# A two-layer graph kernel: a gather table in another row order, and the last chunk of layer 0 in two halves

## The chip, the cores and the metric

The kernel runs on one core of one Trainium2 chip. The metric is the time of one execution on the device in microseconds (us). Before the change it was measured three times: 4514.98, 4522.0 and 4522.93 us, median 4522.0 us. The names of the engines: PE is TensorE, DVE is VectorE, ACT is ScalarE, POOL is GpSimd, SP is SyncE, which here only issues DMAs. A partition is one of the 128 rows of on-chip memory.

## The reference

There are 12500 nodes with 256 features each, and 200000 edges, sorted by their destination node. Cut to what matters:

```python
# layer 0: attention in K = 4 heads of R = 16 numbers
ZU = einsum('nd,kdr->knr', Z, U)                   # 64 numbers per node
zs, zd = ZU[:, src, :], ZU[:, dst, :]
logits = (zs * zd).sum(-1) / sqrt(R)
exp_l = exp(logits - segment_max(logits, dst)[:, dst])
alpha = exp_l / (segment_sum(exp_l, dst)[:, dst] + 1e-16)
agg = segment_sum(alpha[..., None] * zs, dst)
# ... agg and Z through small dense matrices, relu
x = layernorm(x + layer0(x))
# layer 1: mean of the neighbours' rows, two dense matrices
agg = segment_sum(x[src], dst) / max(count, 1)
x = layernorm(x + relu(agg @ W_l.T + b_l + x @ W_r.T) + x)
```

The kernel sums over segments with scans: the edges lie in order of destination, and a running value is kept or restarted by a flag (`keep`) that says whether an edge has the same destination as the one before.

## The kernel before

**Layout.** The edges are dealt out as 128 partitions of 1564 consecutive edges. Layer 0 works them in 46 chunks of C = 34 columns. Chunk c is round i = c // 2, slot s = c % 2; each slot has its own buffers `zs[s]` (source rows), `zd[s]` (destination rows) and `row0[s]` (sums). The nodes are 98 blocks of 128, in NG = 14 groups of GB = 7 blocks (GN = 896 nodes).

**Start.** PE multiplies x by U (L701, L711), ACT copies the result to `zu` (L881), and SP stores each group to the table `zu_rows` in device memory (L391). There, node n is row n, so the seven blocks of one partition go to seven places of 256 bytes each. Meanwhile POOL fetches 98 times 128 pieces of the destination list (`found`, L582), from which DVE works out where each node's edges begin (L1130 to L1145), and ACT's queue writes 46 fills of zeros of 1088 KB each into the table `z_at_start` (L866), from `zero`, an area that lies where slot 1's `zs` will be. `src_i` holds the list of source nodes; ACT copies 34 columns of it at a time into `idx[s]`.

**POOL's order** is written out by hand (L580 to L613): the 98 fetches of `found`; a wait for the stores of `zu_rows`; 34 gathers of source rows for chunk 0 (`gather_zs`); a wait for the fills; 98 scatters of `zu` into `z_at_start`; one gather of `zcar0`; 34 gathers for chunk 1; then, for every later chunk, a wait until the slot's sums are done and its indices are there (`sums_done[s]`, `idx_ready[s]`), and 32 to 34 gathers. Each gather brings 128 rows of 256 bytes, one per partition. One or two columns of every second chunk are fetched by SP and ACT row by row (`zx`, `zx_act`, L435 and L931).

**SP** waits for the scatters and for `zcar0` (L419, L420), then per round loads `zd` for both slots (L441), handles a background group of x, and fetches 128 single rows for `zx`.

**DVE, one chunk** (L1204 to L1276): 64 scans spread the destination rows over the edges (L1220); a product with the gathered rows (L1229), which is where it waits for the gathers; a sum per head (L1231), running maxima (L1240), ACT's exponentials (L943, L946), weighting (L1255), and 64 scans for the sums (L1272). `sums_done` is then raised, ACT stores the chunk and copies the indices of the slot's next chunk (L955, L958).

**After the chunks** the carries between partitions are repaired (the "mend" steps, L1298 to L1347, L618 to L623), then the node stage of layer 0 runs: POOL gathers each node's sums (L635, 7 gathers per group), DVE scales them (L1363 to L1377), PE, ACT and DVE do the dense part and the layer norm (L798 to L824, L1387 to L1426). Eighteen matmuls without use (L832) run on PE just before. Layer 1 gathers rows of x with indices from `src_i` in the same way, and ends with its own node stage.

The order of each engine's instructions is that of the program text; no scheduler changes it.

## Time and profile before

| | |
|---|---|
| median of 3 runs | 4522.0 us |
| the profiled execution | 4529.45 us |
| its span in the trace | 4527.6 us |
| POOL busy | 3300.4 us, 73% |
| DVE busy | 2281.5 us, 50% |
| PE busy | 931.8 us, 21% |
| ACT busy | 785.6 us, 17% |

The profiled execution is one run of its own; between its span and its time lie 1.85 us outside the instructions. Busy time counts no waiting, and POOL's 0.3 us between two gathers are not in it. An engine of high busy share need not be the bound in every stage; which one is, is read from what each waits for. In a row of the timeline, the number in brackets is the idle time before the first instruction and what ended it; "issue" means that nothing in the profile was waited for.

### The profile page before, as it was taken

The numbers are of one execution on the slowest core, as the hardware profiler recorded it, in microseconds if no ns is written. First come the engines' busy times: TensorE is split into PE (matmuls) and PEld (weight loads), VectorE is DVE, ScalarE is ACT, GpSimd is POOL, SyncE is SP. The second block draws the span as 40 slices with busy tenths as digits, with TensorE's granted clock in tenths as the row PEclk, the third lists the DMA queues.
The fourth block names the chain that finished last, engine by engine and source line by source line (L and its number), as shares of the span: only waits on it lengthen the run. The fifth ranks groups of instructions, "written<-read, shape, count | busy, mean of one in ns | idle before, by whom it ended". The sixth has DMA issues, their size and how long they took to land. (4 is left out here: it accounts for less than half of the span.)

```text
span 4527.6 us, 46280 instructions
## 1 busy us (share of the span) xinstructions
PE 931.8 (21%) x3091; PEld 613.9 (14%) x3091; DVE 2281.5 (50%) x9502; ACT 785.6 (17%) x1441; POOL 3300.4 (73%) x3493
## 2 busy tenths in 40 slices
PE   7301112111112000000293221122222221112027
PEld 7301101001001000000151110011111111001025
DVE  2107656666566666566473444344344344334348
ACT  2001101001001000000052222222222222222125
POOL 6677777777777777777565777777777777777755
...
GB/s 349 316 27 123 87 132 97 97 122 97 98 122 96 109 81 89 81 81 138 70 269 161 223 206 213 241 240 241 240 228 214 229 213 207 219 240 232 256 219 322
DMA packets 347584, 795.44 MB, mean 176 GB/s; under 512 B 94902, under 2 KB 235419, under 8 KB 317796
## 3 DMA queue, kind: packets, MB, share of 16 engines
...
## 5 line engine op out<-in xcount | busy, mean ns | idle before, releaser
L575 POOL DMA_INDIRECT sb_big<-x,sb_idx x1549 | 1464.6, 946 | 502.8 <-issue 471.8
L575 POOL DMA_INDIRECT sb_big<-zu_rows,sb_idx x1531 | 1445.2, 944 | 478.4 <-issue 466.3
L1466 DVE SCALAR_TENSOR_TENSOR ps_V<-ps_V,sb_keepc,sb_big 128x256 f32<-128x256 f32 x1518 | 747.6, 493 | 132.7 <-ACT sb_big L1053 79.4
L1053 ACT COPY sb_big<-ps_V 128x1024 f32<-128x1024 f32 (+1 forms) x414 | 399.5, 966 | 1288.2 <-DVE ps_V L1466 1285.3
L762 PE MATMUL ps_T<-sb_ident,sb_xg 128*128 128x128 f32 x392 | 114.6, 390 | 2402.6 <-ACT sb_tileT L898 1225.0
L1466 DVE SCALAR_TENSOR_TENSOR ps_V<-ps_E,sb_keepc,sb_big 128x256 f32<-128x256 f32 x46 | 22.7, 492 | 1020.4 <-DMA sb_big<-x,sb_idx 981.0
L762 PEld LDWEIGHTS ps_T<-sb_ident,sb_xg 128*128 128x128 f32 x392 | 72.1, 201 | 2461.0 <-ACT sb_tileT L898 1236.2
L1272 DVE TENSOR_TENSOR_SCAN sb_big<-ps_E,sb_big 128x34 f32<-128x34 f32 x2944 | 355.3, 203 | 1.6
L1220 DVE TENSOR_TENSOR_SCAN ps_V<-ps_V,sb_big 128x34 f32<-128x34 f32 x2944 | 354.6, 206 | 0.0
L1229 DVE TENSOR_TENSOR sb_big<-ps_V,sb_big 128x2176 f32<-128x2176 f32 x46 | 111.4, 2421 | 351.3 <-DMA sb_big<-zu_rows,sb_idx 351.3
L575 POOL DMA_INDIRECT sb_hn<-rows,sb_nidx x196 | 189.5, 967 | 75.3 <-issue 53.6
L773 PE MATMUL ps_O<-sb_WT,sb_tileT 128*128 128x256 f32 x392 | 203.4, 674 | 0.0
L943 ACT ACTIVATE sb_ex_sb<-ps_E 128x136 f32<-128x136 f32 x46 | 13.0, 283 | 848.6 <-DVE ps_E L1250 848.6
L785 PE MATMUL ps_T<-sb_ident,sb_scratch 128*64 128x128 f32 x4 | 1.1, 421 | 771.5 <-DVE sb_scratch L1303 771.5
L1212 DVE COPY ps_V<-sb_keep 128x34 f32 (+1 forms) x46 | 9.4, 204 | 291.8 <-DMA sb_big<-z_at_start 276.1
L773 PE MATMUL ps_O<-sb_M,sb_tileT 128*128 128x256 f32 x392 | 133.7, 472 | 28.9 <-ACT sb_hn L904 26.3
L575 POOL DMA_INDIRECT sb_hn<-in_dst_dram,sb_frow_i x98 | 95.9, 978 | 49.6 <-issue 29.6
L1255 DVE TENSOR_TENSOR sb_big<-sb_big,ps_E 128x2176 f32<-128x2176 f32 x46 | 111.4, 2422 | 35.1 <-ACT ps_E L946 35.1
L773 PEld LDWEIGHTS ps_O<-sb_WT,sb_tileT 128*128 128x128 f32 x392 | 115.2, 324 | 81.3 <-ACT sb_tileT L898 45.5
L770 PE MATMUL ps_O<-sb_bias,sb_ones_row 1*128 1x256 f32 x196 | 119.4, 710 | 9.0 <-ACT sb_hn L904 6.5
L601 POOL DMA_INDIRECT z_at_start<-sb_big,sb_scat_i x98 | 95.0, 969 | 31.9 <-issue 31.9
L1231 DVE TENSOR_REDUCE sb_logit<-sb_big 128x136 f32<-128x2176 f32 x46 | 111.4, 2421 | 1.6
...
## 6 DMA issues: line engine op xcount, KB each, us to landing
rows<-sb_big SPq DMA_DIRECT2D x46, 3072.0 KB, 10.7
...
```

What stands on the lines that cost most here:

```text
L575: pool.indirect_dma_start(to, None, table, bass.IndirectOffsetOnAxis(ap=index.bitcast(U32), axis=0), **more).then_inc(done, 16)
L601: pool.indirect_dma_start(z_at_start, bass.IndirectOffsetOnAxis(ap=scat_i[:, b:b + 1].bitcast(U32), axis=0), zu[:, b, :], None).then_inc(z ...
L762: mm = pe.transpose(T[0][:, k * P:(k + 1) * P], xg[0][:, b, k * P:(k + 1) * P], ident[:, :])
L770: pe.matmul(o, ones_row[:, :], bias[:, :], start=True, stop=False)
L773: mm = pe.matmul(o, tileT[m % 2][:, k * P:(k + 1) * P], right_of[:, k, :], start=(layer == 0 and k == 0), stop=(k == KD - 1))
L1053: act.copy(slot1[s][:, cols, :], V0[:, first_word:first_word + width].rearrange("p (c f) -> p c f", f=D)).then_inc(col_copied, 1)
L1220: ins = dve.tensor_tensor_scan(zd_full[:, :, f], kp_ps, zd[s][:, :, f], 0.0, ALU.mult, ALU.add)
L1229: dve.tensor_tensor(zd[s], zd_full, zs[s], ALU.mult).then_inc(product_done, 1)
L1231: dve.tensor_reduce(logit[:, :, :].rearrange("p h c -> p c h"), zd[s].rearrange("p c (h r) -> p c h r", r=R), AX_X, ALU.add).then_inc(zd_u ...
L1255: dve.tensor_tensor(zs4, zs4, wide, ALU.mult).then_inc(weighted, 1)
L1272: ins = dve.tensor_tensor_scan(row0[s][:, :, f], ex[:, 0, f // R, :], zs[s][:, :, f], 0.0, ALU.mult, ALU.add)
L1466: dve.scalar_tensor_tensor(out=sums_at(j), in0=before, scalar=keepc[:, j:j + 1], in1=slot1[s][:, j, :], op0=ALU.mult, op1=ALU.add).then_in ...
```

## The change

It has two parts.

**Row order.** Each group of `zu_rows` is now stored partition by partition: node n = 896 g + 128 b + p lies in row 896 g + 7 p + b. A partition's seven blocks are then one run of 1792 bytes. The source list must follow: at the start DVE turns `src_i` into rows of the table (six operations over 1564 columns, and six over one column for `zcar0`'s index), and before layer 0's node stage it turns them back into nodes (nine operations), since layer 1 gathers by node. The multiples of `src_i` for layer 1's single-row fetches are computed before the list is mapped. The copy of the zeros' source has an area of its own, half as large and read twice by each fill. The gathers of chunk 1 stand directly behind those of chunk 0, ahead of the wait for the fills and of the scatters.

**Halves.** Chunk 45, the last of layer 0 (slot 1), is worked as columns 0 to 16 and then columns 17 to 33. The gathers of the first 17 columns count on a semaphore of their own (`found_rows[0]`, used again), so DVE may begin the first half when these have landed; ACT's exponentials and stores go by halves too.

```diff
@@ -327,6 +334,10 @@
             return blocks(dram, g, 0, GB)
 
 
+        def side_by_side(dram, g):
+            return dram[bass.ds(g * GN, GN), :].rearrange("(p b) f -> p b f", p=P)
+
         def node_groups_of(engine, body):
 
             for u in range(NX):
...
-                sp.dma_start(node_group(zu_rows, 2 * i + s), zu[:, bass.ds((2 * i + s) * GB, GB), :]
+                sp.dma_start(side_by_side(zu_rows, 2 * i + s), zu[:, bass.ds((2 * i + s) * GB, GB), :]
                              ).then_inc(zu_stored, 16)
 
...
+                    half = isinstance(pair, int) and pair == NPAIR and s == 1 and j < HC
+                    gather(zs[s][:, j, :], zu_rows, idx[s][:, j:j + 1], found_rows[0] if half else zs_gathered[s])
 
             pool.wait_ge(zu_stored, 16 * NG)
             gather_zs(0, 0, 0, 0)
+            gather_zs(0, 1, 0, 0)
 
             pool.wait_ge(nodes_known, 1)
             for q in range(NZ):
@@ -601,8 +614,8 @@
                 pool.indirect_dma_start(z_at_start, bass.IndirectOffsetOnAxis(ap=scat_i[:, b:b + 1].bitcast(U32), axis=0),
                                         zu[:, b, :], None).then_inc(z_scattered, 16)
 
-            gather(zcar0[:, :], zu_rows, dst_i[:, 1:2], zcar_loaded)
-            gather_zs(0, 1, 0, 0)
+            pool.wait_ge(rows_placed, 2)
+            gather(zcar0[:, :], zu_rows, zcar_i[:, 0:1], zcar_loaded)
 
             def later_rounds(i, pair, odd):
...
                 wait(act, zero_filled[q], 16 * k)
-                act.dma_start(z_flat[:, bass.ds((NZ * k + q) * C * F, C * F)], zero).then_inc(zero_filled[q], 16)
+                act.dma_start(z_flat[:, bass.ds((NZ * k + q) * C * F, C * F)].rearrange("p (a f) -> p a f", a=2),
+                              zero.unsqueeze(1).broadcast_to([P, 2, C * F // 2])).then_inc(zero_filled[q], 16)
 
...
             rounds(act, NG // 2, project)
-            act.wait_ge(edges_loaded, 16 * 6)
+            act.wait_ge(rows_placed, 2)
...
@@ -936,24 +950,28 @@
                 if odd == 0 and later:
                     act.wait_ge(act_fetched, 16 * P * pair)
                     act.copy(zs[1][:, C - 2, :], zx_act[:, :]).then_inc(zx_act_copied, 1)
-                for s in range(2):
-
-                    act.wait_ge(diff_done, 2 * (2 * i + s + 1))
-                    wait(act, weights_read, 2 * i + s)
-                    act.activation(ex_sb[:, :, :].rearrange("p h c -> p (h c)"), E0[:, H * C:2 * H * C], ACT.Exp,
+                for s, lo, hi in ((0, 0, C), (1, 0, HC), (1, HC, C)) if last else ((0, 0, C), (1, 0, C)):
+                    c = 2 * i + s + int(lo > 0)
+                    w = hi - lo
+
+                    act.wait_ge(diff_done, 2 * (c + 1))
...
+            for k, step, width in ((1, S1, D),):
+                last_cols = src_i[:, 0:NCH // step * step * C].rearrange("p (i c) -> p i c", c=step * C)[:, :, 2 * C - 1]
+                dve.tensor_scalar(row_bytes[k][:, :], last_cols, float(4 * width), None, ALU.mult
+                                  ).then_inc(rows_scaled, 1)
+            dve.wait_ge(rows_scaled, 1)
+
+            for row, blk, node_of in ((src_i[:, 0:COLS], block_i, src_i[:, 0:COLS]),
+                                      (zcar_i[:, :], zcar_b[:, :], dst_i[:, 1:2])):
+                done(dve.tensor_scalar(blk, node_of, P.bit_length() - 1, None, ALU.logical_shift_right))
+                done(dve.tensor_scalar(row, node_of, P - 1, None, ALU.bitwise_and))
+                done(dve.scalar_tensor_tensor(out=row, in0=row, scalar=float(GB), in1=blk, op0=ALU.mult, op1=ALU.add))
+                done(dve.tensor_scalar(blk, blk, float(NTH), None, ALU.mult))
+                done(dve.tensor_scalar(blk, blk, NTH_BITS, None, ALU.logical_shift_right))
+                dve.scalar_tensor_tensor(out=row, in0=blk, scalar=float(GN - GB), in1=row, op0=ALU.mult, op1=ALU.add
+                                         ).then_inc(rows_placed, 1)
+            dve.wait_ge(rows_placed, 2)
             done(dve.tensor_tensor(same, dst_i[:, 1:COLS + 1], dst_i[:, 2:COLS + 2], ALU.is_equal))
...
-            for k, step, width in ((0, 2, F), (1, S1, D)):
+            for k, step, width in ((0, 2, F),):
...
-                for s in range(2):
-                    c = 2 * i + s
-                    kp = keep[:, bass.ds(c * C, C)]
-                    kp0 = keep[:, bass.ds(c * C, 1)]
+                last = isinstance(pair, int) and pair == NPAIR
+                for s, lo, hi in ((0, 0, C), (1, 0, HC), (1, HC, C)) if last else ((0, 0, C), (1, 0, C)):
+                    c = 2 * i + s + int(lo > 0)
+                    done_of_slot = i + 1 + int(lo > 0)
+                    w = hi - lo
+                    kp = keep[:, bass.ds((2 * i + s) * C + lo, w)]
+                    kp0 = keep[:, bass.ds((2 * i + s) * C + lo, 1)]
 
...
+                        ins = dve.tensor_tensor_scan(zd_full[:, 0:w, f], kp_ps[:, 0:w], zd[s][:, lo:hi, f], 0.0, ALU.mult, ALU.add)
                     ins.then_inc(zd_filled, 1)
                     dve.wait_ge(zd_filled, c + 1)
-                    dve.tensor_copy(zcar, zd_full[:, C - 1, :]).then_inc(zcar_saved, 1)
-
-                    dve.wait_ge(zs_gathered[s], zs_landed(s, pair, odd))
-                    if s == 1:
+                    dve.tensor_copy(zcar, zd_full[:, w - 1, :]).then_inc(zcar_saved, 1)
+
+                    if last and s == 1 and lo == 0:
+                        dve.wait_ge(found_rows[0], 16 * (NB // 2) + 16 * HC)
+                    else:
+                        dve.wait_ge(zs_gathered[s], zs_landed(s, pair, odd) - (16 * HC if lo > 0 else 0))
+                    if s == 1 and hi == C:
                         wait(dve, zx_copied, i)
                         wait(dve, zx_act_copied, pair)
...
             first_indices(0)
+
+
+            nodes_of = src_i[:, 0:COLS]
+            high, low = (n.rearrange("p b f -> p (b f)")[:, 0:COLS].bitcast(I32) for n in normed)
+            done(dve.tensor_scalar(high, nodes_of, P.bit_length() - 1, None, ALU.logical_shift_right))
+            done(dve.tensor_scalar(high, high, float(NTH), None, ALU.mult))
+            done(dve.tensor_scalar(high, high, NTH_BITS, None, ALU.logical_shift_right))
+            done(dve.tensor_scalar(high, high, float(GN), None, ALU.mult))
+            done(dve.scalar_tensor_tensor(out=nodes_of, in0=high, scalar=-1.0, in1=nodes_of, op0=ALU.mult, op1=ALU.add))
+            done(dve.tensor_scalar(low, nodes_of, float(RTH), None, ALU.mult))
+            done(dve.tensor_scalar(low, low, RTH_BITS, None, ALU.logical_shift_right))
+            done(dve.scalar_tensor_tensor(out=nodes_of, in0=nodes_of, scalar=float(P), in1=high, op0=ALU.mult, op1=ALU.add))
+            done(dve.scalar_tensor_tensor(out=nodes_of, in0=low, scalar=float(1 - GN), in1=nodes_of, op0=ALU.mult, op1=ALU.add))
             scale(0, 0, 0)
 
```

POOL from the end of the `found` fetches to chunk 3, before (`sb_big<-zu_rows` are chunk gathers, `z_at_start` the scatters, `sb_zcar` is `zcar0`; the words in brackets are semaphores waited for):

```order
L575 DMA sb_big<-zu_rows,sb_idx 128x64 [waits zu_stored,idx_ready0]
L575 DMA sb_big<-zu_rows,sb_idx 128x64 x33
L601 DMA z_at_start<-sb_big,sb_scat_i 212736x64 [waits zero_filled2,zero_filled1,zero_filled3,zero_filled0,nodes_known]
L601 DMA z_at_start<-sb_big,sb_scat_i 212736x64 x97
L575 DMA sb_zcar<-zu_rows,sb_big 128x64
L575 DMA sb_big<-zu_rows,sb_idx 128x64 [waits idx_ready1]
L575 DMA sb_big<-zu_rows,sb_idx 128x64 x33
L575 DMA sb_big<-zu_rows,sb_idx 128x64 [waits idx_ready0,sums_done0]
L575 DMA sb_big<-zu_rows,sb_idx 128x64 x33
```

and now:

```order
L586 DMA sb_big<-zu_rows,sb_idx 128x64 [waits zu_stored,idx_ready0]
L586 DMA sb_big<-zu_rows,sb_idx 128x64 x33
L586 DMA sb_big<-zu_rows,sb_idx 128x64 [waits idx_ready1]
L586 DMA sb_big<-zu_rows,sb_idx 128x64 x33
L614 DMA z_at_start<-sb_big,sb_scat_i 212736x64 [waits zero_filled2,zero_filled1,zero_filled3,zero_filled0,nodes_known]
L614 DMA z_at_start<-sb_big,sb_scat_i 212736x64 x97
L586 DMA sb_zcar<-zu_rows,sb_zcar_i 128x64 [waits rows_placed]
L586 DMA sb_big<-zu_rows,sb_idx 128x64 [waits idx_ready0,sums_done0]
L586 DMA sb_big<-zu_rows,sb_idx 128x64 x33
```

The 34 gathers that waited only for `idx_ready1` moved from behind the scatters to ahead of them. Directly behind `zcar0`'s gather now stand the gathers of chunk 2, which wait for `sums_done0`, that is, for DVE's last scan of chunk 0.

DVE at the beginning of layer 0's last chunk, before:

```order
L1212 COPY ps_V<-sb_keep 128x34 [waits zcar_saved,zd_loaded1]
L1213 SCALAR_TENSOR_TENSOR sb_big<-ps_V,sb_keep,sb_big 128x64
L1215 TENSOR_SCALAR ps_V<-sb_keep 128x34
L1216 COPY sb_mx<-sb_mx 128x4
L1220 SCALAR_TENSOR_TENSOR ps_V<-ps_V,sb_big 128x34 [waits kp_copied,zd_begun]
L1220 SCALAR_TENSOR_TENSOR ps_V<-ps_V,sb_big 128x34 x63
L1223 COPY ps_V<-ps_V 128x64 [waits zd_filled]
L1229 TENSOR_TENSOR sb_big<-ps_V,sb_big 128x2176 [waits zx_act_copied,zx_copied,zs_gathered1]
L1231 TENSOR_REDUCE sb_logit<-sb_big 128x34x4 [waits product_done]
```

and now (between the end of the first half and the second half's product the same rows stand again, with the wait for `zs_gathered1` at the product):

```order
L1250 COPY ps_V<-sb_keep 128x17 [waits zcar_saved,zd_loaded1]
L1251 SCALAR_TENSOR_TENSOR sb_big<-ps_V,sb_keep,sb_big 128x64
L1253 TENSOR_SCALAR ps_V<-sb_keep 128x17
L1255 COPY sb_mx<-sb_mx 128x4
L1261 SCALAR_TENSOR_TENSOR ps_V<-ps_V,sb_big 128x17 [waits kp_copied,zd_begun]
L1261 SCALAR_TENSOR_TENSOR ps_V<-ps_V,sb_big 128x17 x63
L1264 COPY ps_V<-ps_V 128x64 [waits zd_filled]
L1273 TENSOR_TENSOR sb_big<-ps_V,sb_big 128x1088 [waits found_rows0]
L1275 TENSOR_REDUCE sb_logit<-sb_big 128x17x4 [waits product_done]
```

The same steps are there over 17 columns, and the first product waits for `found_rows0`. The 64 scans of L1220 and the 64 of L1272 now stand there twice each.

DVE at the start of layer 0's node stage, before:

```order
L1347 COPY sb_scratch<-sb_scratch 128x4
L1353 COPY sb_nidx<-sb_last_i 128x7 [waits mend_dve]
L1353 COPY sb_nidx<-sb_last_i 128x7
L1358 COPY sb_nidx<-sb_last_i 128x7 [waits n_gathered0_0]
L1365 TENSOR_SCALAR sb_rec<-sb_hn 128x28
```

and now:

```order
L1397 COPY sb_nidx<-sb_last_i 128x7 [waits mend_dve]
L1397 COPY sb_nidx<-sb_last_i 128x7
L1478 TENSOR_SCALAR sb_big<-sb_src_i 128x1564
L1479 TENSOR_SCALAR sb_big<-sb_big 128x1564 [waits dve_step]
L1480 TENSOR_SCALAR sb_big<-sb_big 128x1564 [waits dve_step]
L1481 TENSOR_SCALAR sb_big<-sb_big 128x1564 [waits dve_step]
L1482 SCALAR_TENSOR_TENSOR sb_src_i<-sb_big,sb_src_i 128x1564 [waits dve_step]
L1483 TENSOR_SCALAR sb_big<-sb_src_i 128x1564 [waits dve_step]
L1484 TENSOR_SCALAR sb_big<-sb_big 128x1564 [waits dve_step]
L1485 SCALAR_TENSOR_TENSOR sb_src_i<-sb_src_i,sb_big 128x1564 [waits dve_step]
L1486 SCALAR_TENSOR_TENSOR sb_src_i<-sb_big,sb_src_i 128x1564 [waits dve_step]
L1402 COPY sb_nidx<-sb_last_i 128x7 [waits n_gathered0_0,dve_step]
```

Nine operations over 1564 columns stand between the first copies of indices and the wait for the first group's gathers.

## Rows read from the trace of the kernel before

**Rows 1.** Instruction groups, layer 0's gathers: xcount | busy, mean ns | idle before

```profile
L575 POOL DMA_INDIRECT sb_big<-zu_rows,sb_idx x1531 | 1445.2, 944 | 478.4 <-issue 466.3 <-DMA zu_rows<-sb_big 11.9 <-ACT sb_idx L958 0.3
```

**Rows 2.** Waits of POOL over the span: total, times, longest us

```profile
POOL sb_hn L575 <- DVE sb_big L1374: 12.9, 5, 5.7
...
POOL sb_big L575 <- DMA zu_rows<-sb_big: 11.9, 1, 11.9
```

**Rows 3.** Timeline of POOL: start us, us, engine, line, operation [idle before]

```profile
152.71 0.94 POOL L575 DMA_INDIRECT sb_hn<-in_dst_dram,sb_frow_i  x1 [0.30 <-issue]
...
165.51 0.94 POOL L575 DMA_INDIRECT sb_big<-zu_rows,sb_idx  x1 [11.86 <-DMA zu_rows<-sb_big]
...
208.20 1.01 POOL L601 DMA_INDIRECT z_at_start<-sb_big,sb_scat_i  x1 [0.30 <-issue]
...
335.12 0.97 POOL L575 DMA_INDIRECT sb_zcar<-zu_rows,sb_big  x1 [0.30 <-issue]
...
377.59 0.94 POOL L575 DMA_INDIRECT sb_big<-zu_rows,sb_idx  x1 [0.31 <-issue]
...
462.49 0.94 POOL L575 DMA_INDIRECT sb_big<-zu_rows,sb_idx  x1 [0.30 <-issue]
```

**Rows 4.** Timeline of SyncE's queue, the table's last stores and second state loads

```profile
130.18 20.60 SPq L391 DMA_DIRECT2D zu_rows<-sb_big  x4
...
413.66 1.29 SPq L441 DMA_DIRECT2D sb_big<-z_at_start  x2
...
496.22 2.29 SPq L441 DMA_DIRECT2D sb_big<-z_at_start  x2
```

**Rows 5.** Timeline of ACT, index copies that free POOL

```profile
369.86 0.22 ACT L958 COPY sb_idx<-sb_src_i 128x34 int32<-128x34 int32 x1 [11.34 <-DVE sb_big L1272]
...
446.24 0.22 ACT L958 COPY sb_idx<-sb_src_i 128x34 int32<-128x34 int32 x1 [11.34 <-DVE sb_big L1272]
```

**Rows 6.** Windows: us, busy PE, PEld, DVE, ACT, POOL, PEclk, DMA share, GB/s

```profile
200.00:210.00 10.00, 0.00 (x0) 0.00 (x0) 0.00 (x0) 0.00 (x0) 7.56 (x9) 0.50 0.61 226
2310.00:2320.00 10.00, 10.00 (x20) 4.87 (x19) 7.86 (x29) 3.33 (x9) 7.57 (x9) 0.50 0.93 299
```

**Rows 7.** Timeline of POOL, gathers that took longer than 0.94 us

```profile
28.23 2.43 POOL L575 DMA_INDIRECT sb_hn<-in_dst_dram,sb_frow_i  x1 [20.05 <-DVE sb_frow_i L1108]
...
194.23 1.19 POOL L575 DMA_INDIRECT sb_big<-zu_rows,sb_idx  x1 [0.30 <-issue]
```

**Rows 8.** Timeline of DVE, wide operations beside those gathers

```profile
29.56 0.97 DVE L1113 CAST sb_big<-sb_big 128x1564 f32<-128x1564 int32 x1
...
32.26 1.79 DVE L1115 SCALAR_TENSOR_TENSOR sb_big<-sb_big 128x1564 f32<-128x1564 f32 x1
...
194.18 0.43 DVE L1157 TENSOR_SCALAR sb_M<-sb_M 128x512 f32<-128x512 f32 x1
```

**Rows 9.** Timeline of DVE, layer 0's last chunk and its repair

```profile
2185.47 0.19 DVE L1212 COPY ps_V<-sb_keep 128x34 f32<-128x34 f32 x1
...
2206.85 2.42 DVE L1229 TENSOR_TENSOR sb_big<-ps_V,sb_big 128x2176 f32<-128x2176 f32 x1 [12.95 <-DMA sb_big<-zu_rows,sb_idx]
...
2217.54 7.71 DVE L1272 TENSOR_TENSOR_SCAN sb_big<-ps_E,sb_big 128x34 f32<-128x34 f32 x64
...
2225.28 0.20 DVE L1276 COPY sb_scar<-sb_big 128x68 f32<-128x68 f32 x1
...
2229.84 0.42 DVE L1321 TENSOR_TENSOR_SCAN sb_scratch<-sb_scratch 64x128 f32<-64x128 f32 x1
...
2230.18 0.39 DVE L1323 TENSOR_TENSOR_SCAN sb_scratch<-sb_scratch 64x128 f32<-64x128 f32 x1
```

**Rows 10.** Timeline of POOL, DVE and PE, start of layer 0's node stage

```profile
2239.72 0.97 POOL L575 DMA_INDIRECT sb_hn<-rows,sb_nidx  x1 [2.09 <-DMA rows<-sb_scratch,sb_end_i]
...
2249.59 0.17 DVE L1358 COPY sb_nidx<-sb_last_i 128x7 int32<-128x7 int32 x1 [13.56 <-DMA sb_hn<-rows,sb_nidx]
...
2256.77 0.38 PE L809 MATMUL ps_T<-sb_ident,sb_big 128*64 128x128 f32 x2
```

More of the change, by code:

```diff
@@ L81, in gnn_kernel @@
     NZ = 4
+    NTH, NTH_BITS = 147, 10
+    RTH, RTH_BITS = 9363, 16
+    HC = C // 2
     NX = 4
     assert FP * FQ == NF and FQ * FW <= C * F and CA % GC == 0 and NGC % 2 == 1 and C % GC == 2 and NG * GB == NB and NG % NX == 2 and NCH % 4 == 2 and NCH % S1 == 1 and NCH % 2 == 0 and NG < NCH // S1 and 0 < ELAST <= COLS and NF * FW == E
-    assert E <= EP and D == 2 * P
+    assert E <= EP and D == 2 * P and all(b * NTH >> NTH_BITS == b // GB for b in range(NB))
+    assert all(r * RTH >> RTH_BITS == r // GB for r in range(GN)) and GN * RTH < 1 << 24
     zu_rows = nc.dram_tensor("zu_rows", (NP, F), F32, kind="Internal").ap()
```

76 lines of the change are left out of this document (42 added, 34 removed).

## The prediction

> **What bounds the kernel now.** The page shows POOL busy 73% of the span, so I asked first what POOL waits for. In layer 0's chunks the answer is nothing: 1531 gathers of source rows took 1445.2 us, and of the 478.4 us of idle time before them 466.3 are the pause between one gather and the next; the rest is one wait of 11.9 us for the stores of `zu_rows` and 0.3 us for an index [rows 1]. A gather is therefore 0.944 + 0.30 = 1.25 us of POOL's time, and from 165.51 us to the end of layer 0's gathers the stage is as long as POOL's list. Whatever makes POOL stand still there is paid in full; whatever DVE, ACT or DMA gain there is worth nothing, with two exceptions: the chain behind POOL's last gather (DVE's last chunk, the repair), and the places where POOL waits for them.
>
> Then the timeline of POOL at the start [rows 3], in which the reader is to see five marks: the last `found` fetch ends at 152.71 + 0.94 = 153.65; chunk 0's gathers begin at 165.51; the scatters run from 208.20; `zcar0` is gathered at 335.12; chunk 1's gathers end with the row at 377.59, so chunk 2's begin at 378.84. They do not wait: DVE had finished chunk 0 and ACT had copied the indices at 369.86 + 0.22 = 370.08 [rows 5]. The gathers of chunk 1 cover DVE's first chunk.
>
> **Term 1, the stores of the table.** Store by store, 896 pieces of 256 bytes become 128 of 1792 bytes. SP issued the last ones by 130.18 + 20.60 = 150.78 [rows 4], and POOL was released at 165.5, 14.7 us later. This wait is 11.86 us, of which 0.30 is the usual pause: at most 11.56 us can go, and it can't shrink below the moment POOL is free. The other bound is no gain at all, for no row shows a store in large pieces among the fills. I take the last store to land within the 3.2 us that POOL needs anyway after 150.78, since a seventh of the pieces must get through the queues; then the start is set by POOL: 153.95. What is late next is POOL itself.
>
> POOL is, however, slowed by what DVE does beside it. DVE's mapping at the start is four single-source and two two-source operations over 1564 columns. The nearest rows have 0.97 us for a single-source one and 1.79 us for a two-source one, together 4 x 0.97 + 2 x 1.79 = 7.5 us [rows 8]; at 1.79 each it is 10.7 us. DVE is free between about 38 and 98 us and ACT's and POOL's waits for the mapped list come at 150 and later, so the DVE time is hidden. But the operations run while POOL fetches `found`. A gather beside a 0.43 us single-source operation took 1.19 us instead of 0.94 [rows 7, 8], that is 0.25 us lost, or 0.58 per us; the gather at 28.23, beside the cast and its neighbours, took 2.43 us. Bounds: nothing, and all 10.7 us. I take 0.58 x 3.9 = 2.2 us for the single-source ones, 0.8 for the others: 3 us. Chunk 0's gathers then begin at 153.95 + 3 = 157.0 instead of 165.5: **-8.5 us** (from -11.6 to 0).
>
> By the Trainium skill's page GPSIMD Engine Reference, section Specifications, POOL shares its way into on-chip memory with DVE, and contends with DVE instructions in a two-port mode or with two inputs in that memory. The rows at 194.23 and 194.18 show part of it (0.25 us for 0.43), not a full stop; a full stop is rival A.
>
> **Term 2, the order of the gathers.** Chunk 1's 34 gathers (34 x 1.25 = 42.5 us) move from behind `zcar0` to ahead of the scatters. POOL's total is unchanged by that, and they no longer lie beside DVE's first chunk. Chunk 2's gathers use the slot that chunk 0 frees. Chunk 0 needs the scatters and `zcar0` (SP waits for both before it loads `zd`), and from the start of `zcar0`'s gather to the copied indices the trace has 370.08 - 335.12 = 34.96 us [rows 3, 5], plus 0.3 to the next gather: 35.3. Before, `zcar0` and chunk 1's gathers filled 378.84 - 335.12 = 43.7 us. The shift of chunk 2's gathers is thus -8.5 (term 1) + 42.5 (moved ahead) + 35.3 - 43.7 = +25.6 us; the order alone costs 42.5 + 35.3 - 43.7 = **+34.1 us**. POOL will stand still for 35.3 - 1.3 = 34 us between `zcar0`'s gather and chunk 2's. No later place gives it back, as POOL never waits for anything in later chunks [rows 1].
>
> What the new order buys is that POOL would not meet the fills: DMA was still 61% busy in 200 to 210 us [rows 6], and POOL came to the scatters at 208.20 without a wait. In the old order, 8.5 us earlier, it would have met their end and lost a few us. In the new one it comes at 157.0 + 85 = 242 and waits for nothing. This is already in the sum, since I added no wait.
>
> Does the delay disturb more? SP's chain begins after `zcar0`, which now comes at 335.12 - 8.5 + 42.5 = 369.1, 34.0 us later, while POOL is 25.6 later: SP lags by 8.4 us more behind POOL. Its second loads of `zd` were at 413.66 and its third at 496.22, a period of 82.6 us, against POOL's (34 + 33) x 1.25 = 84 and (34 + 32) x 1.25 = 82.5: the lag stays. Chunk 2's indices were ready at 446.24 + 0.22 = 446.5 and POOL needed them at 462.49 [rows 3, 5], 16 us of slack; 7.6 remain. So nothing more is added (if the cover went, rival C).
>
> **Term 3, the last chunk in halves.** Before, the chain from the last landed gather to the end of the chunk is 2225.48 - 2206.85 = 18.6 us [rows 9]. A wide scan is not proportional: 34 columns cost 7.71 / 64 = 0.120 us each, 128 columns 2230.18 - 2229.84 = 0.34 us from one start to the next [rows 9], so 2.34 ns a column and 0.04 us fixed, and 17 columns come to 0.08 us, 64 of them to 5.1 us. The rest of the 18.6 us, 10.9, is products, a sum, maxima and exponentials; half of the columns take about 6.8 by the same split into fixed and per-column parts. A half is 11.9 us behind its product. First half: its 17 gathers have landed 15 x 1.25 = 18.7 us before 2206.85; DVE begins at 2185.47, so product at 2185.47 + 0.45 + 5.1 + 0.2 = 2191.2, end 2203.1. Second half: its own 5.75 us of preparation, product at 2208.8 (later than 2206.85, so the gathers no longer decide), end 2220.7. Gain 2225.5 - 2220.7 = **-4.8 us**. Bounds: with scans exactly halved, 10.7 us behind 2206.85, -7.9; with scans as dear as now, each half has 7.7 twice, +5.6. I take the fitted value.
>
> **Term 4, mapping back.** Nine operations, 6 x 0.97 + 3 x 1.79 = 11.2 us, at most 9 x 1.79 = 16.1. DVE was idle 13.56 us there, to 2249.59, and PE took up the dense part at 2256.77 [rows 10], behind its matmuls without use; the scaled sums come 1.5 us after DVE's wait ends. Even 16.1 is covered for PE. POOL's gathers begin at 2239.72, 3.7 us after DVE is free, so about 7.5 us of the mapping slows them; at the rate above 3 us, in a stage where POOL leads at first and later waits 12.9 us for DVE [rows 2]. Bounds 0 and 7.5; I take **+1.5 us**.
>
> **Sum.** -8.5 + 34.1 - 4.8 + 1.5 = +22.3 us. Against the profiled execution's own 4529.45 us that is 4551.8. It lies 7.45 us above the median of the runs, 4522.0, which is one execution's scatter; from the median the time is 4544.3.
>
> **Rivals.**
> A. DVE's mapping stops POOL altogether. For it: the gather at 28.23 lost 1.5 us, more than the cast beside it lasts. Against it: 0.25 us for 0.43. Price: chunk 0 starts at 153.95 + 7.5 = 161.5, term 1 is -4, term 4 about +6: +31.3, 4553 us. Chance 0.12.
> B. Halving does not pay, since small instructions cost as much as wide ones: +5.6 instead of -4.8, 4555 us. Against it is the 128-column scan. Chance 0.08.
> C. SP becomes the bound: its lag uses up the 16 us, by 8.4 and some more in rounds with background work. At most another 8.4 us: 4553. Chance 0.05.
> D. The node stage runs at another granted clock. It fell to 0.50 at 2310 to 2320 [rows 6], with PE busy throughout, and POOL's 12.9 us of waiting there come of it. If the clock holds, they go: 4531. Chance 0.08.
> E. The other side: the standstill is taken up downstream. SP and not POOL would set the pace of the early rounds, for DVE waits there for `zd`; the 34.1 us would then only eat slack, and -8.5 - 4.8 + 1.5 = -11.8 gives 4510 us. It decides as soon as less than 12 us of the standstill are exposed. Against it: POOL's waits in rows 1, which total 12.2 us. Chance 0.04.
> F. Half of both, within 9 us of before: 0.03.
>
> **Chances.** The forecast has 0.60; its own range is 4536 to 4552. With A to D the range is 4531 to 4558; E and what lies beyond are left out. 0.2% (9 us) is about what a measurement of this kernel tells from no change. Slower: forecast, A, B, C and D, 0.93, less a little of D: 0.92. Same 0.04, faster 0.04.
>
> **What would show it.** POOL's first gather of `zu_rows` near 157, with a wait under 1 us for the stores; a wait of about 34 us at chunk 2's first gather, ended by ACT's index copy; none at the scatters; the 17-column scans at 0.08 us; DVE's last chunk ending about 14 us behind the last landed gather instead of 18.6; `found` fetches 3 us longer in sum. It is wrong if POOL's standstill before chunk 2 is much under 34 us, or if POOL waits again in later chunks.

## The result, and the profile after

| | median us | runs | ratio to before, 95% interval |
|---|---|---|---|
| before | 4522.8 | 6 | |
| after | 4549.75 (4542.98 to 4555.68) | 6 | 1.006 [1.0046, 1.0074] |

The changed kernel is 26.9 us slower. 4544 was forecast, inside 4531 to 4558, and slower with 0.92. The profiled execution of after took 4543.07 us (span 4541.3), among the shorter of its six; that of before 4529.45. The two profiles therefore lie only 13.6 us apart, and the first thing to find out was which stretch hides the other 13 us.

The forecast named marks on POOL's timeline; here they are in the kernel after, to be read beside [rows 3, 7, 10]. The columns are those of rows 3.

```profile
27.30 2.43 POOL L586 DMA_INDIRECT sb_hn<-in_dst_dram,sb_frow_i  x1 [20.27 <-DVE sb_frow_i L1126]
...
32.14 2.53 POOL L586 DMA_INDIRECT sb_hn<-in_dst_dram,sb_frow_i  x1 [0.30 <-issue]
...
38.50 2.54 POOL L586 DMA_INDIRECT sb_hn<-in_dst_dram,sb_frow_i  x1 [0.30 <-issue]
41.34 1.52 POOL L586 DMA_INDIRECT sb_hn<-in_dst_dram,sb_frow_i  x1 [0.31 <-issue]
...
156.87 0.94 POOL L586 DMA_INDIRECT sb_big<-zu_rows,sb_idx  x1 [0.30 <-issue]
...
242.53 1.01 POOL L614 DMA_INDIRECT z_at_start<-sb_big,sb_scat_i  x1 [0.30 <-issue]
...
369.44 0.98 POOL L586 DMA_INDIRECT sb_zcar<-zu_rows,sb_zcar_i  x1 [0.30 <-issue]
...
405.29 0.96 POOL L586 DMA_INDIRECT sb_big<-zu_rows,sb_idx  x1 [34.87 <-ACT sb_idx L976]
...
490.19 0.95 POOL L586 DMA_INDIRECT sb_big<-zu_rows,sb_idx  x1 [0.30 <-issue]
...
2231.11 0.94 POOL L586 DMA_INDIRECT sb_big<-zu_rows,sb_idx  x1 [0.30 <-issue]
...
2264.17 2.79 POOL L586 DMA_INDIRECT sb_hn<-rows,sb_nidx  x1 [2.07 <-DMA rows<-sb_scratch,sb_end_i]
2267.26 1.40 POOL L586 DMA_INDIRECT sb_hn<-rows,sb_nidx  x1 [0.30 <-issue]
2268.97 1.52 POOL L586 DMA_INDIRECT sb_hn<-rows,sb_nidx  x1 [0.30 <-issue]
2270.79 1.51 POOL L586 DMA_INDIRECT sb_hn<-rows,sb_nidx  x1 [0.30 <-issue]
...
2419.15 0.94 POOL L586 DMA_INDIRECT sb_big<-x,sb_idx  x1 [27.40 <-DMA x<-sb_big]
```

Read it as a column of starts and subtract those of before. Chunk 0's gathers begin 8.6 us earlier and without a wait; the scatters begin at 242.53, without a wait too; `zcar0` comes 34.3 us later; chunk 2's gathers begin at 405.29 instead of 378.84, behind 34.87 us in which POOL stands still. From there to the start of layer 0's last gather it takes 1825.8 us, before 1825.7 (2204.51 less 378.84): nothing of the 26.5 us is given back in 45 chunks. The node stage's gathers begin at 2264.17 instead of 2239.72, **24.45 us later**. But layer 1's first gather of `x` comes only 14.8 us later (before, it began at 2404.36). So the missing 10 us lie in the node stage between the two.

ACT's index copies and SyncE's loads of `zd`, beside [rows 4, 5], in this order of views:

```profile
404.19 0.22 ACT L976 COPY sb_idx<-sb_src_i 128x34 int32<-128x34 int32 x1 [11.35 <-DVE sb_big L1316]
...
479.82 0.22 ACT L976 COPY sb_idx<-sb_src_i 128x34 int32<-128x34 int32 x1 [11.35 <-DVE sb_big L1316]
```

```profile
447.47 1.29 SPq L452 DMA_DIRECT2D sb_big<-z_at_start  x2
```

Both are 33.6 to 34.3 us later than before. POOL meets the next copied index at 490.19 with 490.19 - 480.04 = 10.1 us to spare, of 16.0 before. The waits of POOL (in total, times, longest us) say the same for the whole span:

```profile
POOL sb_big L586 <- ACT sb_idx L976: 35.8, 4, 34.9
...
POOL sb_hn L586 <- DVE sb_big L1418: 0.6, 2, 0.3
```

One wait of 34.9 and three that come to 0.9 us together. The second row is the node stage's wait for DVE, 12.9 us in [rows 2]. The windows show why it went. Columns as in [rows 6]; first after, then the same 140 us of before:

```profile
200.00:210.00 10.00, 0.00 (x0) 0.00 (x0) 0.00 (x0) 0.00 (x0) 7.55 (x8) 0.50 0.79 295
210.00:250.00 40.00, 0.00 (x0) 0.00 (x0) 0.00 (x0) 0.00 (x0) 30.41 (x32) 0.50 0.14 26
...
2264.00:2404.00 140.00, 135.47 (x465) 71.30 (x464) 105.53 (x349) 68.09 (x158) 96.96 (x98) 0.93 0.73 230
```

```profile
2240.00:2380.00 140.00, 138.23 (x430) 72.22 (x428) 91.75 (x319) 63.34 (x146) 92.40 (x98) 0.83 0.71 223
```

TensorE's granted clock, counted from the start of the node gathers, was 0.93 over 140 us in this execution and 0.83 in that of before, and the PE finished 465 matmuls in it instead of 430. That is what rival D describes, and it happened in the profiled execution of after; whether the change is its cause is taken up behind the experiments. The first two windows bear on the fills: they are done by 210, 32 us before POOL comes to the scatters.

DVE's last chunk, beside [rows 9], and the mapping back:

```profile
2212.59 5.71 DVE L1261 TENSOR_TENSOR_SCAN ps_V<-ps_V,sb_big 128x17 f32<-128x17 f32 x64
...
2218.47 1.28 DVE L1273 TENSOR_TENSOR sb_big<-ps_V,sb_big 128x1088 f32<-128x1088 f32 x1
...
2230.88 0.20 DVE L1320 COPY sb_scar<-sb_big 128x68 f32<-128x68 f32 x1
...
2237.26 1.28 DVE L1273 TENSOR_TENSOR sb_big<-ps_V,sb_big 128x1088 f32<-128x1088 f32 x1
...
2243.89 5.80 DVE L1316 TENSOR_TENSOR_SCAN sb_big<-ps_E,sb_big 128x17 f32<-128x17 f32 x64
2249.72 0.20 DVE L1320 COPY sb_scar<-sb_big 128x68 f32<-128x68 f32 x1
...
2264.04 1.79 DVE L1482 SCALAR_TENSOR_TENSOR sb_src_i<-sb_big,sb_src_i 128x1564 int32<-128x1564 int32 x1
2265.86 0.97 DVE L1483 TENSOR_SCALAR sb_big<-sb_src_i 128x1564 int32<-128x1564 int32 x1
...
2267.88 1.79 DVE L1485 SCALAR_TENSOR_TENSOR sb_src_i<-sb_src_i,sb_big 128x1564 int32<-128x1564 int32 x1
2269.70 1.79 DVE L1486 SCALAR_TENSOR_TENSOR sb_src_i<-sb_big,sb_src_i 128x1564 int32<-128x1564 int32 x1
```

Neither product waits: the gathers do not decide here, DVE's own list does. The chunk ends at 2249.92, 17.9 us behind the end of POOL's last gather (2232.05); before it was 20.0 (2225.48 less 2205.45). Counted as the prediction does, from the landing of that gather (1.4 us later before, and taken as the same here), that is about 16.5 instead of 18.6, where 14 was forecast. The halves are worth 2.2 us, not 4.8. The mapping ends at 2271.49, and the four node gathers that begin under it last 2.79, 1.40, 1.52 and 1.51 us.

Two more rows of DVE, from the start of the kernel, stand beside POOL's fetches at 38.50 and 41.34:

```profile
38.43 1.79 DVE L1149 TENSOR_TENSOR sb_big<-sb_big 128x1564 f32<-128x1564 int32 x1
40.26 1.79 DVE L1150 SCALAR_TENSOR_TENSOR sb_big<-sb_big 128x1564 f32<-128x1564 f32 x1
```

The fetch at 38.50 begins 0.07 us into the first of them and ends at 41.04, 0.82 us after the end of that operation (40.22); the one at 41.34 ends at 42.86, 0.81 us after the end of the second (42.05). The node gathers at 2267.26, 2268.97 and 2270.79 end 0.81 or 0.82 us after the DVE operations under which they began (2267.85, 2269.67, 2271.49). This is used under rival A.

### The profile page after: what moved, and what is told of

It reads as the page before. It is cut to its first block and busy times, and to the rows that moved or that the text cites. A ratio compares the mean times of both kernels' runs of the same rounds, so it can differ in the third digit from the quotient of the medians.

```text
span 4541.3 us, 46461 instructions
## 1 busy us (share of the span) xinstructions
PE 914.5 (20%) x3091; PEld 603.9 (13%) x3091; DVE 2309.5 (51%) x9672; ACT 785.9 (17%) x1442; POOL 3307.0 (73%) x3493
## 3 DMA queue, kind: packets, MB, share of 16 engines
q14 instruction: 340, 2.79, 0.2%
## 5 line engine op out<-in xcount | busy, mean ns | idle before, releaser
L1316 DVE TENSOR_TENSOR_SCAN sb_big<-ps_E,sb_big 128x34 f32<-128x34 f32 (+1 forms) x3008 | 359.1, 204 | 1.6
L1261 DVE TENSOR_TENSOR_SCAN ps_V<-ps_V,sb_big 128x34 f32<-128x34 f32 (+1 forms) x3008 | 358.4, 220 | 0.0
L1273 DVE TENSOR_TENSOR sb_big<-ps_V,sb_big 128x2176 f32<-128x2176 f32 (+1 forms) x47 | 111.5, 2373 | 218.4 <-DMA sb_big<-zu_rows,sb_idx 218.4
L1250 DVE COPY ps_V<-sb_keep 128x34 f32 (+2 forms) x47 | 9.4, 199 | 402.8 <-DMA sb_big<-z_at_start 395.8
L959 ACT ACTIVATE sb_ex_sb<-ps_E 128x136 f32<-128x136 f32 (+1 forms) x47 | 13.2, 282 | 774.8 <-DVE ps_E L1294 774.4
L586 POOL DMA_INDIRECT sb_hn<-in_dst_dram,sb_frow_i x98 | 99.7, 1017 | 49.8 <-issue 29.6
L1299 DVE TENSOR_TENSOR sb_big<-sb_big,ps_E 128x2176 f32<-128x2176 f32 (+1 forms) x47 | 111.5, 2373 | 37.0 <-ACT ps_E L963 37.0
L1275 DVE TENSOR_REDUCE sb_logit<-sb_big 128x136 f32<-128x2176 f32 (+1 forms) x47 | 111.6, 2373 | 1.6
## 6 DMA issues: line engine op xcount, KB each, us to landing
rows<-sb_big SPq DMA_DIRECT2D x46, 1280.0 KB, 13.6
```

The source lines that it names most:

```text
L586: pool.indirect_dma_start(to, None, table, bass.IndirectOffsetOnAxis(ap=index.bitcast(U32), axis=0), **more).then_inc(done, 16)
L1261: ins = dve.tensor_tensor_scan(zd_full[:, 0:w, f], kp_ps[:, 0:w], zd[s][:, lo:hi, f], 0.0, ALU.mult, ALU.add)
L1273: dve.tensor_tensor(zd[s][:, lo:hi, :], zd_full[:, 0:w, :], zs[s][:, lo:hi, :], ALU.mult).then_inc(product_done, 1)
L1275: dve.tensor_reduce(logit[:, :, 0:w].rearrange("p h c -> p c h"), zd[s][:, lo:hi, :].rearrange("p c (h r) -> p c h r", r=R), AX_X, ALU.add ...
L1299: dve.tensor_tensor(zs4, zs4, wide, ALU.mult).then_inc(weighted, 1)
L1316: ins = dve.tensor_tensor_scan(row0[s][:, lo:hi, f], ex[:, 0, f // R, 0:w], zs[s][:, lo:hi, f], 0.0, ALU.mult, ALU.add)
```

## The experiments

The theory of the experiments is that POOL's list is the stage; the standstill before chunk 2 is exposed in full, and the rest are small terms. The rival is that the time comes from the other edits (the mapping, the halves) or from the node stage's clock, which alone differed by 10 us between the two profiles. Experiments 1 to 4 are set against 19 runs of the kernel before with a median of 4520.16 us, 5 to 7 against 23 with 4523.67 us.

**1. The order undone.** The kernel after with chunk 1's gathers back in their place:

```diff
             gather_zs(0, 0, 0, 0)
-            gather_zs(0, 1, 0, 0)
...
             gather(zcar0[:, :], zu_rows, zcar_i[:, 0:1], zcar_loaded)
+            gather_zs(0, 1, 0, 0)
```

> The changed kernel with one thing undone: chunk 1's 34 gathers stand again behind zcar0's gather. Theory (POOL's list decides, and the moved gathers exposed DVE's first chunk): POOL's 34.9 us wait before chunk 2 is gone; chunk 0's gathers still begin near 156.9, POOL comes to the scatters near 199.6 and waits 5 to 10 us for the fills; chunk 2's gathers begin 0 to 5 us before the old 378.8; the whole 4518 to 4526 us, against 4549.75 with the change. Rival (the mapping on DVE and the two halves cost the time, the order little): above 4540 us, with a wait of POOL in the later chunks or a longer tail.

Measured: 4522.28 us (10 runs), ratio 1.0002 [0.9991, 1.0013]. Its timeline of POOL:

```profile
206.39 1.01 POOL L613 DMA_INDIRECT z_at_start<-sb_big,sb_scat_i  x1 [7.34 <-issue]
...
333.28 0.97 POOL L586 DMA_INDIRECT sb_zcar<-zu_rows,sb_zcar_i  x1 [0.30 <-issue]
334.56 0.96 POOL L586 DMA_INDIRECT sb_big<-zu_rows,sb_idx  x1 [0.30 <-issue]
...
2235.78 2.79 POOL L586 DMA_INDIRECT sb_hn<-rows,sb_nidx  x1 [2.06 <-DMA rows<-sb_scratch,sb_end_i]
```

That is inside the 4518 to 4526 us expected. The order alone is worth 27.5 us if the medians are subtracted (4549.75 less 4522.28), 24.8 us if each is first set against its own runs of before (26.9 less 2.1), and 28.4 us at the start of the node gathers. The standstill before chunk 2 is gone; in its place POOL is idle for 7.34 us before the scatters, of which 0.3 is the usual pause. The row calls it "issue", but what stands in the program ahead of that instruction is the wait for the fills and for DVE's `nodes_known`. DVE is not the one waited for: its last operation before the scatters ends at 196.95. POOL came to chunk 0's gathers at 156.47 here, 9.0 us before its old time, and to the scatters 1.8 us before it. So most of term 1's gain is only to be had if something stands between chunk 0's gathers and the scatters.

**2. Only as much moved as the fills need.** Six of chunk 1's 34 gathers (6 x 1.25 = 7.5 us) ahead of the scatters, 28 behind `zcar0`:

```diff
             gather_zs(0, 0, 0, 0)
-            gather_zs(0, 1, 0, 0)
+            pool.wait_ge(idx_ready[1], 1)
+            for j in range(6):
+                gather(zs[1][:, j, :], zu_rows, idx[1][:, j:j + 1], zs_gathered[1])
...
             gather(zcar0[:, :], zu_rows, zcar_i[:, 0:1], zcar_loaded)
+            for j in range(6, C):
+                gather(zs[1][:, j, :], zu_rows, idx[1][:, j:j + 1], zs_gathered[1])
```

> The changed kernel with only 6 of chunk 1's 34 gathers ahead of the scatters and 28 behind zcar0's gather. Theory: the 6 take 7.5 us and fill the wait for the fills, the scatters begin at 207 to 210, the other 28 (35 us) cover DVE's first chunk; POOL waits under 2 us before chunk 2, whose gathers begin at 371 to 374 (before: 378.8). Layer 0's chunks end about 8 us earlier than before the change, the whole 4510 to 4518 us. Rival (the early rounds are set by SyncE's row fetches, so an earlier POOL gains nothing): 4520 us or more, with POOL waiting in later chunks.

Measured: 4513.0 us (4506.45 to 4515.8, 10 runs), ratio 0.998 [0.9968, 0.9992]: 7.2 us below before. POOL:

```profile
207.09 1.01 POOL L616 DMA_INDIRECT z_at_start<-sb_big,sb_scat_i  x1 [0.30 <-issue]
...
2228.81 2.79 POOL L586 DMA_INDIRECT sb_hn<-rows,sb_nidx  x1 [2.06 <-DMA rows<-sb_scratch,sb_end_i]
```

There is no wait at the scatters and none before chunk 2, whose gathers begin at 370.25 (371 to 374 was expected). 28 gathers behind `zcar0` are 28 x 1.25 = 35 us, and the indices need 34.96: it just fits. The node gathers begin 10.9 us earlier than before.

**3. The order alone.** The kernel before with chunk 1's gathers ahead of the scatters, and nothing else but a zero area of its own for the fills, which would otherwise lie in the slot that is gathered into:

```diff
-        zero = regA[:, C * F:2 * C * F]
+        zero = in_big(C * F // 2)
...
+            gather_zs(0, 1, 0, 0)
...
-            gather_zs(0, 1, 0, 0)
...
-                act.dma_start(z_flat[:, bass.ds((NZ * k + q) * C * F, C * F)], zero).then_inc(zero_filled[q], 16)
+                act.dma_start(z_flat[:, bass.ds((NZ * k + q) * C * F, C * F)].rearrange("p (a f) -> p a f", a=2),
+                              zero.unsqueeze(1).broadcast_to([P, 2, C * F // 2])).then_inc(zero_filled[q], 16)
```

> The kernel before with only the order of the gathers changed (and the zeros in an area of their own, which it needs): no row order, no mapping, no halves. Theory: chunk 0's gathers begin near 165.5 behind the wait of 11.9 us, POOL stands still 34 to 35 us before chunk 2, whose gathers begin at 378.8 + 34 = 413; the whole 4553 to 4560 us. Rival (mapping and halves cost the time): within 5 us of 4522.

Measured: 4549.74 us (4 runs), ratio 1.0074 [1.0057, 1.0091].

```profile
163.35 1.02 POOL L575 DMA_INDIRECT sb_big<-zu_rows,sb_idx  x1 [11.37 <-DMA zu_rows<-sb_big]
...
411.29 0.96 POOL L575 DMA_INDIRECT sb_big<-zu_rows,sb_idx  x1 [34.97 <-ACT sb_idx L959]
...
2272.41 0.97 POOL L575 DMA_INDIRECT sb_hn<-rows,sb_nidx  x1 [2.08 <-DMA rows<-sb_scratch,sb_end_i]
```

The standstill is as expected, the median 3 us under the 4553 to 4560 us expected. With the mapping and the halves absent the loss is all there: 34.97 us of standstill. Chunk 2 comes 32.45 us late and chunk 0 2.2 us early, so the order is 34.6 us. And with the table stored in small pieces the wait of 11.4 us for it is back.

**4. Both mappings left out.** Instead of the mapping at the start only the copy of the first node stands; the nine operations in the node stage are gone. The gathers then bring other rows of the table than the reference asks for, as many and as large, so the kernel serves for its timeline alone:

```diff
-            for row, blk, node_of in ((src_i[:, 0:COLS], block_i, src_i[:, 0:COLS]),
...
-                dve.scalar_tensor_tensor(out=row, in0=blk, scalar=float(GN - GB), in1=row, op0=ALU.mult, op1=ALU.add
-                                         ).then_inc(rows_placed, 1)
+            dve.tensor_copy(zcar_i[:, :], dst_i[:, 1:2]).then_inc(rows_placed, 2)
...
-            nodes_of = src_i[:, 0:COLS]
...
-            done(dve.scalar_tensor_tensor(out=nodes_of, in0=low, scalar=float(1 - GN), in1=nodes_of, op0=ALU.mult, op1=ALU.add))
```

> The changed kernel without both mappings of the source list (the gathers then read other rows of the table, as many and as large). Theory: DVE's wide operations slow POOL's descriptor work; without them the last of the 98 found fetches ends 3 to 4 us earlier and chunk 0's gathers begin at 152.5 to 154, if the stores of the table have landed by then; the first four node gathers of layer 0 take 0.95 us each in place of 2.8 to 1.4, so together 7 us less. The standstill before chunk 2 stays at 34.9 us. If the first gathers of found stay as slow (about 3 us lost in all), that part is a cold start or DVE's remaining operations, and not the mapping.

Measured in one profiled execution: 4539.93 us. POOL:

```profile
26.01 2.43 POOL L586 DMA_INDIRECT sb_hn<-in_dst_dram,sb_frow_i  x1 [18.98 <-DVE sb_frow_i L1126]
28.75 2.58 POOL L586 DMA_INDIRECT sb_hn<-in_dst_dram,sb_frow_i  x1 [0.30 <-issue]
31.63 1.50 POOL L586 DMA_INDIRECT sb_hn<-in_dst_dram,sb_frow_i  x1 [0.30 <-issue]
...
153.49 0.94 POOL L586 DMA_INDIRECT sb_big<-zu_rows,sb_idx  x1 [1.00 <-DMA zu_rows<-sb_big]
...
2258.86 0.96 POOL L586 DMA_INDIRECT sb_hn<-rows,sb_nidx  x1 [2.06 <-DMA rows<-sb_scratch,sb_end_i]
```

Three fetches are still slow without the mapping (together 3.7 us over 0.94 each); with it seven are (together 7.15 us over). The mapping at the start costs POOL 3.5 us; the other 3.7 belong to operations of DVE that the kernel before had too (3.2 us there). The stores of the table have landed at 153.5 here, 12 us before they had in the kernel before: of term 1's price, the landing was taken nearly right. The node gathers are back to 0.96 and 0.94 us, 3.4 us less for the four; the expectation's "7 us less" was their whole length.

**5. Better halves.** Experiment 2, with the last chunk's preparation made once over all 34 columns, and the rest split at 20 and 14 columns instead of 17 and 17:

```diff
-    HC = C // 2
+    HC = 20
...
+                    if lo > 0:
+                        for done_step in (kp_copied, zd_begun, kneg_done, mcar_done, zd_filled, zcar_saved):
+                            dve.sem_inc(done_step, 1)
+                    else:
...
-                        ins = dve.tensor_tensor_scan(zd_full[:, 0:w, f], kp_ps[:, 0:w], zd[s][:, lo:hi, f], 0.0, ALU.mult, ALU.add)
+                        ins = dve.tensor_tensor_scan(zd_full[:, :, f], kp_ps, zd[s][:, :, f], 0.0, ALU.mult, ALU.add)
...
-                    dve.tensor_tensor(zd[s][:, lo:hi, :], zd_full[:, 0:w, :], zs[s][:, lo:hi, :], ALU.mult).then_inc(product_done, 1)
+                    dve.tensor_tensor(zd[s][:, lo:hi, :], zd_full[:, lo:hi, :], zs[s][:, lo:hi, :], ALU.mult).then_inc(product_done, 1)
```

> e2 with the last chunk's preparation (64 scans and what goes with them) done once over all 34 columns, and the split after column 20 in place of 17. Theory (the halved chunk is limited by DVE's own work: fixed 4.4 us a preparation and 6.4 us a half behind the product, both worked out from 17 and 34 columns): the chunk ends about 33.2 us after DVE begins it, where it took 37.8 with two preparations, so the end comes about 13.5 us behind POOL's last gather in place of 17.9; the whole 4 to 5 us under e2, 4506 to 4511 us. Rival (the second half waits for the gathers anyway): the second product begins within 2 us of the last landed gather and the end comes no more than 2 us earlier than in e2.

Measured: 4513.42 us (10 runs), ratio 0.9973 [0.9958, 0.9988]: 10.3 us below before, and above the 4506 to 4511 us expected. DVE:

```profile
2192.59 6.15 DVE L1323 TENSOR_TENSOR_SCAN sb_big<-ps_E,sb_big 128x20 f32<-128x20 f32 x64
...
2199.49 1.09 DVE L1280 TENSOR_TENSOR sb_big<-ps_V,sb_big 128x896 f32<-128x896 f32 x1 [0.51 <-issue]
...
2205.42 5.43 DVE L1323 TENSOR_TENSOR_SCAN sb_big<-ps_E,sb_big 128x14 f32<-128x14 f32 x64
2210.89 0.20 DVE L1327 COPY sb_scar<-sb_big 128x68 f32<-128x68 f32 x1
```

The chunk ends 14.4 us behind POOL's last gather (2196.68), 3.5 us better than with equal halves (13.5 us behind was expected), and the node gathers begin at 2223.99 instead of 2228.81. The medians of 2 and 5 can't tell the two apart (ratios that overlap).

**6. The mapping back moved** behind the last statistics of the node stage, where POOL has no gathers to be slowed, on experiment 2's kernel; its scratch lies in `rows0_words` there:

```diff
-            high, low = (n.rearrange("p b f -> p (b f)")[:, 0:COLS].bitcast(I32) for n in normed)
...
+            high, low = (rows0_words[:, k * COLS:(k + 1) * COLS].bitcast(I32) for k in range(2))
```

> e2 with the mapping back to nodes moved from the start of layer 0's node stage to its end, where POOL waits for x1 to be stored. Theory (DVE's wide operations slow POOL's descriptor work only where POOL has some): the first four node gathers take 0.95 us each in place of 2.79, 1.40, 1.52 and 1.52, 3.4 us less, and the 11.9 us of mapping at the end lie under the wait for x1 (27 us in e2), so layer 1's first gather is not later. Rival (layer 1's first indices come late): that wait grows, ended by DVE's copy of indices instead of the stores, and eats the gain.

Measured in one profiled execution: 4525.28 us. The rival held. First DVE, then POOL:

```profile
2387.99 0.17 DVE L1432 SCALAR_TENSOR_TENSOR sb_shiftm<-sb_mv,sb_rstd 128x7 f32<-128x7 f32 x1
2388.07 0.97 DVE L1492 TENSOR_SCALAR sb_big<-sb_src_i 128x1564 int32<-128x1564 int32 x1
...
2397.78 1.79 DVE L1500 SCALAR_TENSOR_TENSOR sb_src_i<-sb_big,sb_src_i 128x1564 int32<-128x1564 int32 x1
```

```profile
2228.38 0.97 POOL L586 DMA_INDIRECT sb_hn<-rows,sb_nidx  x1 [2.06 <-DMA rows<-sb_scratch,sb_end_i]
...
2400.97 0.94 POOL L586 DMA_INDIRECT sb_big<-x,sb_idx  x1 [49.87 <-DVE sb_idx L1505]
```

The node gathers take 0.97 and 0.94 us again, and POOL's wait before layer 1 now ends with DVE's index copy, behind the mapping. From DVE's last small operation (2387.99) to POOL's first gather of `x` it is 12.98 us; it was 8.7 in experiment 2, before and after. So 4.3 us are paid at the end, for 3.4 saved on the four gathers and 0.4 on the scatter ahead of them (1.03 us instead of 1.43).

**7. Experiments 5 and 6 together.**

> e2, the preparation done once and the mapping back at the end of the node stage, together. Theory: the gains add, 4.4 and 0 to 3.4 us under e2's 4513: 4504 to 4510 us, 0.2 to 0.4% under the kernel before. Rival (the node stage's length is set by PE's granted clock, which varies by some 10 us a run): no difference from e2 that the runs can tell.

Measured: 4511.79 us (4504.88 to 4528.36, 12 runs), ratio 0.9974 [0.9962, 0.9987]: not told apart from 5, and above the 4504 to 4510 us expected. Moving the mapping gains nothing that the runs can tell. In its profile too POOL's first gather of `x` comes 12.98 us behind DVE's last small operation. Best are thus 2, 5 and 7, all 7 to 12 us below before.

**The node stage over nine profiles.** From the first node gather to layer 1's first gather of `x`, and the mean granted clock in the first 140 us:

| kernel | node gathers start | stage, us | clock |
|---|---|---|---|
| before | 2239.72 | 164.6 | 0.83 |
| after | 2264.17 | 155.0 | 0.93 |
| 1 order undone | 2235.78 | 167.1 | 0.81 |
| 2 six ahead | 2228.81 | 155.4 | 0.93 |
| 3 order alone | 2272.41 | 151.9 | 0.93 |
| 4 no mapping | 2258.86 | 156.4 | 0.92 |
| 5 prepared once | 2223.99 | 162.5 | 0.86 |
| 6 mapped late | 2228.38 | 172.6 | 0.85 |
| 7 both | 2223.85 | 173.7 | 0.81 |

With a mean of 0.92 to 0.93 the stage takes 152 to 156 us; with 0.81 to 0.86 it takes 163 to 174 (6 and 7 hold the 4.3 us of late mapping). Kernels 2 and 5 do the same in this stage, and kernel 1 does what after does. The runs of one kernel say it without a profile: of after's six, three with a mean clock of 0.550 or 0.551 over the whole execution took 4543 to 4546 us, and three with 0.548 or 0.549 took 4554 to 4556. So the 10 us missing between the profiles of before and after belong to the execution, not to the change. It also means that after's median of 4549.75 lies in the gap between two groups, and is known to a few us only. The row in which the clock stands at 0.50 in [rows 6] is the lower of the two levels, 1.2 of 2.4 GHz, and the PE was busy all through it. What sets the moment at which it falls is not settled by these runs.

## Why the prediction was right, point by point

The start of the node gathers is a mark ahead of that stage. Its shift, plus what the mapping takes behind it (3.4 us, or 4.3 where it is late), should be the difference of the medians:

| kernel | shift of the mark | + mapping | difference of medians |
|---|---|---|---|
| after | +24.45 | +27.9 | +26.9 |
| 1 | -3.9 | -0.5 | +2.1 |
| 2 | -10.9 | -7.5 | -7.2 |
| 3 | +32.7 | (none) +32.7 | +29.6 |
| 5 | -15.7 | -12.3 | -10.3 |
| 7 | -15.9 | -11.6 | -11.9 |

Each agrees within 3.1 us. Each shift is taken from one profile of each kernel. That the 3.4 us reach the end is inferred from these sums; no pair of runs shows it alone.

- **Term 1, the stores: right, -8.6 for -8.5, with some luck.** The stores landed by 153.5 (153.95 was assumed). The mapping cost POOL 3.5 us where 3 was taken, and against before the fetches lost 3.9 us more; but POOL also began them 0.9 us earlier in this execution (27.30, before 28.23; the nine profiles have 26.01 to 28.23), which made up for it. Experiment 3 shows the wait of 11.4 us with the small pieces. This term is worth something only because the list goes on behind it: in experiment 1 POOL lost 7.0 of its 9.0 us to the fills. The prediction said this of the old order, at "a few us".
- **Term 2, the order: right, +35.1 for +34.1.** The standstill is 34.87 us, released by ACT's copy, 34.97 us after `zcar0`'s gather starts, as before. The 1.0 us more is 0.6 from the copied index to the next gather, and 0.5 from the gathers: chunk 0's 34 took 43.2 us (before 42.7), with seven of 1.00 to 1.07 us beside operations of DVE. Nothing took it up downstream: rival E is out. SyncE lags more, and 10.1 us of slack remain where 7.6 was expected: rival C is out. (The indices ready at 446.5 and needed at 462.49, which the prediction calls chunk 2's, are chunk 4's; the slack is the one meant.)
- **Term 3, the halves: direction right, size wrong, -2.2 for -4.8.** The mis-sized term is the half itself. It takes 12.4 us behind its product (2218.47 to 2230.88), not 11.9, and its scans 5.71 / 64 = 0.089 us, not 0.080. Both are paid twice, as DVE's list and not the gathers sets the end. The fixed part of a scan had been fitted through a 128-column scan over 64 partitions in another place, at 0.04 us and 2.34 ns a column. The widths now known (14 columns 0.085, 17 columns 0.089, 20 columns 0.096, 34 columns 0.120) lie near a line with about 0.06 us fixed and 1.7 ns a column. Rival B, that small instructions cost as much as wide ones, is out: the halves gain. Experiment 5 gained 3.5 us with one preparation instead of two and the split at 20 columns; no run takes the two apart.
- **Term 4, mapping back: direction right, size wrong, +3.4 for +1.5.** The four node gathers under DVE's nine operations lose 3.4 us (3 was expected), but by the sums above no part of it is absorbed, whereas I had taken half of it as covered.
- **Rival A, DVE's mapping stops POOL altogether: out at its price, but nearer to the mechanism than the forecast.** 7.3 us of the mapping lie beside node gathers (2264.17 to 2271.49), and 3.4 us are lost; at the start 7.6 us of it cost 3.5. So the sum is the forecast's. But the forecast's way to it, a slowdown of 0.58 us per us of DVE's work and "not a full stop", does not hold. The fetch at 38.50 began 0.07 us into an operation with two inputs of 1.79 us and ended 0.82 us after it: it lost 1.60 us of the 1.72 left. All 84 gathers and scatters over 1.3 us in the nine profiles follow one pattern. 54 end 0.80 to 0.85 us after the end of the DVE operation under which they began, with one input or with two. The other 30 were caught once more near their end by a following single-source operation, and end 0.11 to 0.14 us after that one (the one at 2264.17 ends at 2266.96, after 2266.83). Even the row that the forecast took for a partial slowdown fits: the gather at 194.23 ended at 195.42, 0.81 us after DVE's operation (194.61). POOL thus stood still from about 0.13 us after a gather's start until that operation ended. It lost less than the whole mapping because the other 0.81 us of a gather and the pause of 0.30 us run on beside DVE. Where two-source operations stood at its end, the gather was not held. The page SBUF — State Buffer of the Trainium skill (section SBUF: two separate sides) has the engine that comes second block for the whole instruction, beside a DVE operation in a two-port mode or, where it reads that memory itself, one with two inputs there. The trace agrees, for single-source and for two-source operations, with the loss of 1.60 us at 38.50 as its plainest row. The pattern is read from traces; no run was made for it, and what a gather does in its first 0.13 and its last 0.13 us no run shows.
- **Rival D, the node stage's clock: seen in the profile, but as scatter.** At 0.93 POOL's waits for DVE did go, as it says. It moved 10 us between the two profiled executions, and cancels in the medians to within the 3.1 us of the table.

Sum: 22.3 + 1.0 + 2.6 + 1.9 + 0.15 (the other chunks) - 0.1 = 27.9 us, against 26.9 measured. The forecast shift of 22.3 us was 4.6 us low, mostly from terms 3 and 4.
